# Selective-scan tiles on VectorE taken in pairs that share one repeat of B in PSUM, with products written in place in one ring of seven buffers

**Profiler page.** How to read it: one execution, slowest core, us unless ns; L and a number is a source line. 1 busy time by engine, 2 the same in 40 slices (tenths; PEclk the granted TensorE clock), 3 DMA queues, 4 the chain that set the end, 5 groups by cost and what they waited for, 6 DMA issues and landing times. The chain is left out here.

```text
span 11313.3 us, 94804 instructions
## 1 busy us (share of the span) xinstructions
PE 8727.5 (77%) x26272; PEld 2204.7 (19%) x26272; DVE 10171.9 (90%) x6087; ACT 7035.0 (62%) x10714; POOL 9739.4 (86%) x4231
## 2 busy tenths in 40 slices
PE   7876678876779677868777787888687877787757
PEld 2211111211112111212112121122111221122213
DVE  4999999999999999989999889999899989998873
ACT  4665566665666556677565765666756666567644
POOL 4899999899998999989998889988899889998860
PEclk8865577865779567769777787788677876776766
DMA  4676768667665566556777677867676555655550
GB/s 114 140 147 130 143 155 173 145 137 144 163 163 140 143 150 171 144 130 150 165 158 150 135 142 157 170 144 142 131 176 159 147 141 131 175 151 119 126 139 11
DMA packets 1779117, 1627.04 MB, mean 144 GB/s; under 512 B 1323598, under 2 KB 1324912, under 8 KB 1778588
## 3 DMA queue, kind: packets, MB, share of 16 engines
q1 hardware_dynamic: 1778588, 1620.97, 63.7%
HBM read 623.22 MB, written 192.15 MB: 72 GB/s over the span
## 5 line engine op out<-in xcount | busy, mean ns | idle before, releaser
L1701 POOL TENSOR_TENSOR pr<-hs,crep 128x1024 f32<-128x1024 f32 x3072 | 7184.2, 2353 | 1101.5 <-DVE hs L1595 488.3
L1595 DVE TENSOR_TENSOR_SCAN hs<-dec,carry,ps 128x1024 f32<-128x1024 f32 x1728 | 4054.5, 2346 | 241.3 <-POOL pr L1701 18.4
L1079 PE MATMUL ps<-sbc,selb 96*128 96x512 bf16 x4608 | 1840.6, 491 | 1846.2 <-DVE hs L1595 1298.4
L1580 DVE TENSOR_TENSOR ps<-ps,dur 128x1024 f32<-128x1024 f32 x2304 | 2788.1, 1210 | 342.2 <-PE ps L1079 235.9
L1344 ACT ACTIVATE dec<-dtr,ac 128x1024 f32<-128x1024 f32 x2304 | 2610.7, 1136 | 427.4 <-DVE hs L1595 425.8
L1092 PE MATMUL ps<-pr,red 128*32 128x512 f32 x12288 | 2269.9, 821 | 26.1 <-POOL pr L1701 18.1
L1351 ACT ACTIVATE carry<-hs 128x1 f32<-128x1 f32 x2304 | 457.0, 199 | 2341.9 <-DVE hs L1595 2176.5
L1595 DVE TENSOR_TENSOR_SCAN hs<-dec,zero,ps 128x1024 f32<-128x1024 f32 x576 | 1351.4, 2346 | 72.2 <-ACT dec L1344 1.4
L889 PE MATMUL ps<-xb,tapw 96*96 96x512 f32 x2304 | 1192.0, 639 | 64.9 <-ACT sd L1176 62.3
L1079 PEld LDWEIGHTS ps<-sbc,selb 96*128 96x128 bf16 x4608 | 374.6, 108 | 3960.9 <-DVE hs L1595 2396.0
L1344 ACT ACTIVATE ps<-dtr,ac 128x1024 f32<-128x1024 f32 x768 | 848.2, 1105 | 406.1 <-DVE hs L1595 405.9
(11 more groups left out here) (228 smaller groups left out, 7675.1 us busy)
## 6 DMA issues: line engine op xcount, KB each, us to landing
dtr<-de SPq DMA_DIRECT2D x768, 512.0 KB, 8.0
dur<-us SPq DMA_DIRECT2D x768, 512.0 KB, 8.4
crep<-bc_d SPq DMA_DIRECT2D x512, 512.0 KB, 6.4
ust<-u_d SPq DMA_DIRECT2D x256, 384.0 KB, 6.5
y_d<-yst SPq DMA_DIRECT2D x768, 128.0 KB, 4.5
sd<-y_d SPq DMA_DIRECT2D x448, 192.0 KB, 3.7
brep<-bc_d SPq DMA_DIRECT2D x128, 512.0 KB, 5.8
u_d<-sd SPq DMA_DIRECT2D x64, 384.0 KB, 3.5
```

The lines of the kernel that those rows point to most:

```text
L1079: mm = pe.matmul(ps[:, SLOT + 2 * (n % RS) + hf, :], selb[:, i % GT // 2, :], sbc[:, w % 2, B * hf:B * (hf + 1)], start=True, stop=True)
L1580: dve.tensor_tensor(slot(n), slot(n), dur[:, 2 * (G % 2) + i % 2, :], ALU.mult).then_inc(bu_v, 1)
L1595: dve.tensor_tensor_scan(hs[:, n % RH, :], dec[:, others(n) % RD, :], slot(n), init, ALU.mult, ALU.add).then_inc(scan_v, 1)
L1701: pool.tensor_tensor(pr[:, n % RP, :], hs[:, n % RH, :], crep[:, q, :], ALU.mult).then_inc(prod_g, 1)
```

**Starting point.**

| | before |
|---|---|
| time, median of 3 runs | 11323.42 us (11311.85 to 11330.34) |
| span of the profiled execution | 11313.3 us |
| VectorE (DVE) busy | 10171.9 us, 90% |
| GpSimd (POOL) busy | 9739.4 us, 86% |
| TensorE (PE) busy | 8727.5 us, 77% |
| ScalarE (ACT) busy | 7035.0 us, 62% |
| DVE scans, 3072 tiles | 4054.5 + 1351.4 + 671.4 + 670.6 us |
| DVE inputs, 2304 tiles | 2788.1 us |
| POOL products, 3072 tiles | 7184.2 us |
| PE repeats of B, 4608 matmuls | 1840.6 us |

**Computes.**

```python
# per state-space layer: K = 4 directions, D = 192 channels, N = 16 states, L = 4096 steps
x_dbl = einsum('bkdl,kcd->bkcl', xs, x_proj_w)
dts, Bs, Cs = split(x_dbl, [R, R + N], axis=2)
delta = softplus(einsum('bkrl,kdr->bkdl', dts, dt_w) + dt_b)
def step(h, inp):
    u_t, dt_t, B_t, C_t = inp
    h = exp(dt_t[..., None] * A) * h + (dt_t * u_t)[..., None] * B_t[:, :, None, :]
    y = einsum('bkdn,bkn->bkd', h, C_t)
    return (h, y)
```

**Change tried.** Tiles are taken in pairs. `fill` repeats B once for a pair instead of once for a tile, into the slot `first_free(p)`. VectorE makes the first tile's input out of that slot into the other slot, then the second tile's input in place, and then runs the two scans one behind the other. The input of the even tile now waits for the scan of the tile before it (it overwrites that tile's slot); the repeat of B for a pair waits for the first scan of the pair before. The pairs of GpSimd get no repeat, as before. The three buffers of states and the four of products become one ring of seven, `hx`, in which `product` multiplies in place; so a scan waits for the reduction of the tile seven before instead of for the product and the carry of the tile three before, and a product waits for ScalarE's copy of that tile's last state instead of for the reduction of the tile four before.

```diff
@@ -35,7 +35,7 @@
 NP = NT // 2
 TAIL = NCH - 1
 
-RS, RH, RD, RP = 2, 3, 3, 4
+RS, RD, RX = 2, 3, 7
 C8 = L // B
 ROWS = B // SIDE
 
@@ -183,6 +183,25 @@
     return (GT - 2) * (n // GT) + min(n % GT, GT - 2)
 
 
+def filled(p):
+
+
+    return (NQ - 1) * (p // NQ) + min(p % NQ, NQ - 1)
+
+
+def first_free(p):
+
+
+    return filled(p) % 2
+
+
+def slot_of(n):
+
+
+    f = first_free(n // 2)
+    return f if n % 2 == (0 if on_pool(n) else 1) else 1 - f
+
+
 def other(m):
     return GT * (m // (GT - 2)) + m % (GT - 2)
 
@@ -283,8 +302,8 @@
         dtr = sb("dtr", [128, 4, T])
         dur = sb("dur", [128, 4, T])
         dec = sb("dec", [128, RD, T])
-        hs = sb("hs", [128, RH, T])
-        pr = sb("pr", [128, RP, T])
+        hx = sb("hx", [128, RX, T])
+        pr, hs = hx[:, 0:4, :], hx[:, 4:RX, :]
         crep = sb("crep", [128, NQ, T])
         yst = sb("yst", [128, B])
         brep = sb("brep", [128, T])
@@ -367,7 +386,7 @@
         ps = ctx.enter_context(nc.psum_tensor("ps", [128, 8, B], F32))
 
         def slot(n):
-            b = SLOT + 2 * (n % RS)
+            b = SLOT + 2 * slot_of(n)
             return ps[:, b:b + 2, :].rearrange("p b t -> p (b t)")
 
         def lane(c, overlapped):
@@ -1070,13 +1089,13 @@
                 pe.matmul(ps[0:CH, PB, :], dtw[:, order[s][1], k, h * CH:(h + 1) * CH], xdf[XD:XROWS, :],
                           start=True, stop=True, tile_position=(XD, 0)).then_inc(z_p, 1)
 
-            def fill(n):
-                w, i = divmod(n, NT)
-                if i == 0:
+            def fill(p):
+                w, r = divmod(p, NP)
+                if r == 0:
                     pe.wait_ge(s_a, 6 * w + 6)
-                after(pe, scan_v, n - RS + 1)
+                after(pe, scan_v, 2 * p - 1)
                 for hf in range(2):
-                    mm = pe.matmul(ps[:, SLOT + 2 * (n % RS) + hf, :], selb[:, i % GT // 2, :],
+                    mm = pe.matmul(ps[:, SLOT + 2 * first_free(p) + hf, :], selb[:, r % NQ, :],
                                    sbc[:, w % 2, B * hf:B * (hf + 1)], start=True, stop=True)
                 mm.then_inc(fill_p, 1)
 
@@ -1090,7 +1109,7 @@
                     for j in range(2):
                         strip = 2 * hf + j
                         mm = pe.matmul(ps[32 * strip:32 * strip + 32, YB, :], red[:, :],
-                                       pr[:, (2 * m + j) % RP, B * hf:B * (hf + 1)], start=(q == 0), stop=(q == NQ - 1))
+                                       hx[:, (2 * m + j) % RX, B * hf:B * (hf + 1)], start=(q == 0), stop=(q == NQ - 1))
                 mm.then_inc(red_p, 1)
 
             def prepare_at(place, w):
@@ -1126,8 +1145,8 @@
                     run(side)
                 for i in range(NT):
                     n = w * NT + i
-                    if n + 1 < W * NT and not on_pool(n + 1):
-                        fill(n + 1)
+                    if i % 2 == 1 and n + 1 < W * NT and not on_pool(n + 1):
+                        fill((n + 1) // 2)
                     if i % 2 == 0 and n >= 4:
                         reduce2((n - 4) // 2)
                     for tick in (2 * i, 2 * i + 1):
@@ -1307,7 +1326,7 @@
                 if r:
                     act.wait_ge(sub_p, 4 * w + 2 * hf + r)
                 else:
-                    after(act, fill_p, others(NT * (w - 1)))
+                    after(act, fill_p, filled(NP * (w - 1)))
                 act.activation(sbc[:, w % 2, B * hf:B * (hf + 1)], ps[0:CH, PB, :], ACT.Identity).then_inc(s_a, 1)
 
             def keep_z(h, hf, w):
@@ -1348,7 +1367,7 @@
                 w, i = divmod(n, NT)
                 if w % NCH < TAIL:
                     act.wait_ge(scan_v, n + 1)
-                    act.activation(carry[:, i:i + 1], hs[:, n % RH, T - 1:T], ACT.Identity).then_inc(carry_a, 1)
+                    act.activation(carry[:, i:i + 1], hx[:, n % RX, T - 1:T], ACT.Identity).then_inc(carry_a, 1)
 
             def collect(E):
                 w, g = divmod(E, NG)
@@ -1576,23 +1595,24 @@
                 i, G = n % NT, n // GT
                 if i % GT == 0:
                     dve.wait_ge(du_in[G % 2], 32 * (G // 2 + 1))
-                dve.wait_ge(fill_p, others(n) + 1)
-                dve.tensor_tensor(slot(n), slot(n), dur[:, 2 * (G % 2) + i % 2, :], ALU.mult).then_inc(bu_v, 1)
+                if n % 2 == 0:
+                    after(dve, scan_v, n)
+                dve.wait_ge(fill_p, filled(n // 2) + 1)
+                dve.tensor_tensor(slot(n), slot(n | 1), dur[:, 2 * (G % 2) + i % 2, :], ALU.mult).then_inc(bu_v, 1)
 
             def states(n):
                 w, i = divmod(n, NT)
                 dve.wait_ge(exp_a, n + 1)
-                after(dve, prod_g, n - RH + 1)
-                after(dve, carry_a, carries(n - RH + 1) if n >= RH else 0)
+                after(dve, red_p, (n - RX) // 2 + 1 if n >= RX else 0)
                 init = carry[:, i:i + 1] if w % NCH else zero[:, 0:1]
                 if on_pool(n):
                     G = n // GT
                     dve.wait_ge(bup_g, 2 * G + 2 - i % 2)
-                    dve.tensor_tensor_scan(hs[:, n % RH, :], slot(n), bup[:, :] if i % 2 else dur[:, 2 * (G % 2), :], init,
+                    dve.tensor_tensor_scan(hx[:, n % RX, :], slot(n), bup[:, :] if i % 2 else dur[:, 2 * (G % 2), :], init,
                                            ALU.mult, ALU.add).then_inc(scan_v, 1)
                 else:
                     dve.wait_ge(bu_v, others(n) + 1)
-                    dve.tensor_tensor_scan(hs[:, n % RH, :], dec[:, others(n) % RD, :], slot(n), init,
+                    dve.tensor_tensor_scan(hx[:, n % RX, :], dec[:, others(n) % RD, :], slot(n), init,
                                            ALU.mult, ALU.add).then_inc(scan_v, 1)
 
             dve.wait_ge(first_in, NFIRST * 16)
@@ -1632,12 +1652,16 @@
                         side = follow(head, side)
                 if w % STEPS == STEPS - 1:
                     run(side)
-                for i in range(NT):
+                for i in range(0, NT, 2):
                     if not on_pool(i):
                         inp(w * NT + i)
                     next(side, None)
-                    states(w * NT + i)
+                    if not on_pool(i):
+                        inp(w * NT + i + 1)
                     next(side, None)
+                    for n in (w * NT + i, w * NT + i + 1):
+                        states(n)
+                        next(side, None)
             run(beside(plan[NSC + 1], stages, False))
 
 
@@ -1697,8 +1721,10 @@
                 pool.wait_ge(scan_v, n + 1)
                 if i < GT and i % 2 == 0:
                     pool.wait_ge(crep_in[q], 16 * (w + 1))
-                after(pool, red_p, (n - RP) // 2 + 1 if n >= RP else 0)
-                pool.tensor_tensor(pr[:, n % RP, :], hs[:, n % RH, :], crep[:, q, :], ALU.mult).then_inc(prod_g, 1)
+                if w % NCH < TAIL:
+                    pool.wait_ge(carry_a, carries(n + 1))
+                v = hx[:, n % RX, :]
+                pool.tensor_tensor(v, v, crep[:, q, :], ALU.mult).then_inc(prod_g, 1)
 
             def input_on_pool(n):
                 w, G, j = n // NT, n // GT, n % 2
```

**Outcome.** The edit cost 0.79% of the run time.

| | before | after |
|---|---|---|
| time, median | 11322.22 us (11311.85 to 11330.34) | 11409.73 us (11405.19 to 11413.42) |
| ratio | 1 | 1.0079, 95% interval 1.0065 to 1.0093 |
| span of the profiled execution | 11313.3 us | 11409.9 us |
| VectorE busy | 10171.9 us | 10067.2 us |
| VectorE idle, span less busy | 1141.4 us | 1342.7 us |

The change makes the kernel slower by 0.8%. The durations of VectorE's records add up to the same as before (10446.6 us before, 10442.4 us after; the busy time is lower because more of the records overlap), so the loss is idle time of VectorE. Where the earlier trace rows had one input and one scan in turn, the timeline after, in the stretch from 3618 to 3641 us, shows two and two. Columns: start us, duration us, engine, line, operation [idle before <- what ended it].

What follows compares the result with a forecast made beforehand. VectorE was taken to bound the windows, 10171.9 us busy. From 11323 us, 200 us came off for fewer dependent gaps and 60 us went on for the decay wait: about 11180 us, range 11010 to 11370 us.

Steps and rivals of the forecast that it cites:

- The likeliest sum: Whole kernel: 11323 us, less 200 us for VectorE's gaps, plus 60 us for the decay wait, about 11180 us.
- the wait for reductions that the ring saves: GpSimd: the ring frees it of 472 us of waiting, off VectorE's path, and pays with a wait for ScalarE's carry.
- its strongest rival: GpSimd's late inputs for tiles 6 and 7: 230 us more, plus 60 us of late repeats, about 11470 us; slower: 0.20.
- the 60 us of late repeats: Repeats of B, in the slower case only: 60 us added to the 230 us of late GpSimd inputs.
- The rhythm: VectorE's gaps between inputs and scans: 0.21 us saved per pair, 1152 pairs, 240 us, counted as 200 us.
- 60 us for waits: VectorE's wait for the decay of GpSimd's first tile: 79 us may grow by 60 us, losing 1.3 us of slack.
- Its two named parts: VectorE's waits: the repeat of B stays at 236 us; the decay's 79 us may grow by 60 us.

**Why the prediction was wrong.**

The prediction was 11180 us with a range up to 11370 us; the kernel took 11410 us, slower than before (11322 us) where faster had been forecast.

**The main cause of the measured outcome** is the one line that makes GpSimd's in-place product wait for ScalarE's copy of the tile's last state. Without that wait the changed kernel takes 11180 us (0.9877 of before); with it, 11410 us (1.0079). The kernel without it copies out of a tile of zeros at the same cost, and so leaves out the carry of the state from one time chunk to the next. That line put alone into the kernel before makes it take 11568 us instead of 11312 us (1.0222). The price is 229 us in the pair order and 256 us tile by tile, or 220 us tile by tile when the ring comes with it.

**How the wait reaches VectorE.** Every eight tiles, VectorE needs an input that GpSimd makes behind its products. In the changed kernel VectorE waits 291.5 us for it, against 6.2 us before and 52.9 us in the changed kernel without the wait for the copy; TensorE's reductions wait 404.5 us for products, against 18.1 us before and 130.0 us in the same kernel without the wait.

The copy itself takes 0.20 us and usually starts at once: worked out from the timelines, it begins 0.03 us after the end of the scan in the median. But it stands in ScalarE's program order behind the convolution's, the softplus' and the attention's activations, so that the mean is 0.9 us and one copy in ten starts about 3 us or more late, in the kernel before already. A table load, a 1.91 us activation and another table load held one copy back until 7.0 us after its scan. GpSimd is busy for 85% of the span, and often doesn't make up such delays before the next input is due. From the timelines: before, that input was ready 2.45 us (median) ahead of the end of the scan in front of its own, and later than that end in 19 of 384 groups of eight tiles. With the new order alone and the old buffers it was 1.53 us and 99 groups, with the whole change 0.01 us and 181 groups: both halves of the change use up the same slack, the new wait the larger part.

Of table loads, the Trainium skill, page "ScalarE: Activation LUTs", section "What ACT_TABLE_LOAD costs", gives about 1283 ns for the load and, with a drain, about 2.66 us for a switch to another set. The trace agrees with the first, 1.28 us, and not with the second: from the end of the activation in front of a load to the start of the one behind it, the shortest of 384 cases is 1.31 us, and the measurement decides.

**The step that failed.** The likeliest sum was 11323 - 200 + 60 us and gave GpSimd's new wait for ScalarE's copy no term: the prediction set it against the wait for reductions that the ring saves, "off VectorE's path", with no price for it. The runs showed that wait to be on VectorE's path: GpSimd waited 903.5 us for copies, and the kernel took 229 us longer with the wait than without it. The prediction did name the same way, late copies and late inputs of GpSimd, as its strongest rival, at 230 us, and left it the chance of slower, 0.20. That the figure comes so near is partly luck: it took 0.6 us in each of 384 groups of eight, while VectorE waited for that input 155 times, 1.9 us each in the mean; and the 60 us of late repeats that it added did not come (235.9 us before, 213.2 us after). The trace of before had what was wanted to give the wait a term: one copy in ten is about 3 us late or more, and GpSimd's input has 2.45 us in hand.

**The rhythm was right, and larger than counted.** The prediction counted 200 us for fewer steps on VectorE that wait for the one right before them. With the pairs alone (the new order and the shared repeat, but the old buffers), the gaps below 0.2 us between VectorE's records, overlaps counted as negative, went from +19 to -325 us: 344 us. A pair fell from 7.22 to 6.88 us, by 0.34 and not 0.21 us, because the input that waits for the scan before it costs less than was taken from the scan that waits for its input: +0.03 us, not +0.13 us.

**The lost slack of the pair order was counted too small.** The prediction added 60 us for waits, all for the decay; with the pairs alone VectorE's gaps above 0.2 us grew from 837 to 1048 us, by 211 us. Its two named parts came out well: the wait for the repeat of B stayed (235.9 us before, 235.2 us with the pairs alone), and the wait for the decay grew by 42 us. It left out GpSimd's input (6.2 to 56.1 us), and VectorE's woven work that waits for ScalarE and TensorE (a step of the feed-forward, 52.2 to 82.5 us, and the residual addition after the state-space layer, 42.4 to 58.1 us). The rest of the 211 us is spread over small waits and was not followed.

**Two errors cancelled.** With the copy's wait taken away the time is 11180 us, the number predicted, but by 342 us of rhythm less 209 us of waits instead of 200 less 60. That it is the same number is luck.

**The deeper ring bought little.** GpSimd's 472 us of waiting for reductions did vanish. Yet in the pair order the ring without the wait for the copy took 11180 us (11151.92 to 11195.09) against 11193 us (11176.02 to 11216.01) for the old buffers, which overlap. Tile by tile and with the wait for the copy, the ring took 11532 us (11500.89 to 11546.48) against 11568 us (11551.21 to 11580.42) for the old buffers: 36 us less, and these don't overlap. With three buffers of states the late products also held up ordinary scans for 119.3 us; with the ring that wait is gone, which is likely where the 36 us come from, but no run shows it by itself.

**What stays open.** A copy made by an engine that isn't late, or one that stands earlier in ScalarE's order, was not tried. That the woven work is what delays the copy rests on the timelines, not on a run that moved it. How much of the price goes through GpSimd's late input and how much through TensorE's late reductions was not separated by a run either.

**What to carry to other kernels.**

A buffer reused in place turns every reader of the old contents into something the writer has to wait for, a reader of one column too: price the wait by how late that reader's engine is in its program order, not by how short its instruction is. Here an engine busy for 85% of the span that feeds the bounding engine at a fixed place of the program was on the path; where that is so, give a new wait on it a term in the sum. When a change has two parts, such as a new order and a new buffer scheme, time each alone before judging the whole: here one was worth -119 us and the other +220 us.

**What the runs showed of the hardware.**

On VectorE an instruction that waits for the result of the one right before it starts later than one that doesn't. An input followed by its own scan left 0.13 us between the records, an input followed by a scan that needed an older result overlapped by 0.09 us: 0.22 us for one dependent step. A scan followed by an input that waits for it left 0.03 us, without that wait it overlapped by 0.08 us. These are medians over 1074 to 2167 steps of the timelines before and after. The Trainium skill, page "VectorE: DVE Perf Modes", section "The DRAIN you can't avoid", says that eight copies in a row take the same time whether each of them raises a semaphore or only the last. No run here repeats that: here every one of these steps raises a semaphore, and what costs 0.22 us is to wait for the result of the instruction right before.
